# A macaron block (FFN, feature attention, FFN) on one core: ones filled in place, q and k moved by pairs of heads, division by four heads, a zero-padded projection, and a new order on every engine

## The diff under test

- The constant 1/16 is no longer moved by two DMAs from a small tile; GpSimd fills `qk_packed` with it, by slot and pair of heads (8 fills of 1024 elements a row), and the moves of q and k overwrite three rows of four.
- q and k are moved by pairs of heads: 48 DMAs of half the size for 24. The columns of `wqk` are laid out to suit.
- The division takes four heads: 8 calls for 16.
- The projection is kept in two copies, each with zeros in the other half's rows (two more fills). Ten of the 32 heads (0, 1, 2, 3, 7, 10, 11, 17, 23, 26) use `feature_product_padded`, which runs over 128 rows in place of 64.
- `w1` is loaded on SyncE's queue as all else but `b1`, and the order of loads is new.
- The order of calls on all engines, and the PSUM bank that each uses, are new. The starts are shown below.

```diff
+            def set_ones(slot, p):
+                nc.gpsimd.memset(qk_packed[:, slot, 2 * p:2 * p + 2, :].bitcast(F32), 1.0 / HD).then_inc(ones_set[p], 1)
+            def set_padding(s):
+                nc.gpsimd.memset(proj_padded[:, s, :, :].bitcast(F32), 0.0).then_inc(padding_set, 1)
-            def set_sixteenth():
-                nc.gpsimd.memset(sixteenth[:, :], 1.0 / HD).then_inc(sixteenth_set, 1)
...
-            def move_qk(c, g, term):
+            def move_qk(c, p, term):
+                g, half = divmod(p, 2)
                 source, ready = (qk_lo, qk_lo_ready) if term == LO_HI else (qk_hi, qk_hi_ready)
                 wait(sp, ready, 2 * c + g + 1)
-                wait(sp, feat_sum, HEADS * (c - 2) + HALF * (g + 1) if c >= 2 else 0)
-                sp.dma_start(qk_packed[term::TERMS, c % 2, g * HALF:(g + 1) * HALF, :].bitcast(F32),
-                             source[:, g, :].bitcast(F32)).then_inc(qk_moved[g], 16)
+                if c < 2:
+                    wait(sp, ones_set[p], c + 1)
+                else:
+                    wait(sp, feat_sum, HEADS * (c - 2) + 2 * (p + 1))
+                sp.dma_start(qk_packed[term::TERMS, c % 2, 2 * p:2 * p + 2, :].bitcast(F32),
+                             source[half * KROWS:(half + 1) * KROWS, g, :].bitcast(F32)).then_inc(qk_moved[p], 16)
...
             load_x(0)
             load_x(1)
+            load_w1()
             load_wqkv()
-            load_w2()
+            load_wout()
             load_x(2)
             load_b2()
-            load_wout()
+            load_w2()
+            load_proj(1, HI_LO)
+            load_proj(1, HI_HI)
             load_x(3)
...
-            move_ones(0)
-            move_ones(1)
...
+            def feature_product_padded(n):
+                c, h = divmod(n, HEADS)
+                wait_packed(n)
+                for s in range(2):
+                    mm = pe.matmul(wide[n % 2][:, s, :], proj_padded[:, s, h, :], qk_packed[:, c % 2, h, :],
                                    start=True, stop=True)
                 mm.then_inc(feat_sum, 1)
...
             pe.wait_ge(ident_set, 1)
-            turn_normed(0, 0, 0, 1, GA)
-            warm_up(GB)
-            turn_weights(GC)
-            for _ in range(2):
-                warm_up(GB)
-            turn_normed(0, 0, 1, 2, GA)
-            turn_normed(0, 1, 0, 1, SO)
-            for _ in range(5):
-                warm_up(GB)
-            turn_normed(0, 1, 1, 2, SO)
-            turn_normed(0, 2, 0, 1, W0A)
-            for _ in range(2):
-                warm_up(GB)
-            turn_b1(W0B)
-            turn_normed(0, 2, 1, 4, W0A)
-            up_high(0, 0, 0, GB)
+            for _ in range(7):
+                warm_up(GA)
+            turn_b1(GB)
+            turn_normed(0, 0, 0, 2, GC)
+            warm_up(GA)
+            turn_weights(SO)
+            warm_up(GA)
+            pe.wait_ge(b1_ready, 1)
+            up_high(0, 0, 0, GB)
...
             def divide(m, bank):
-                c, p = divmod(m, PAIRS)
-                sums = bank[:, 0:2 * NB * VW].rearrange("p (h j w) -> p h j w", h=2, j=NB)
-                wait(dve, mixed, m + 1)
+                c, p = divmod(m, 2)
+                sums = bank[:, 0:HALF * NB * VW].rearrange("p (h j w) -> p h j w", h=HALF, j=NB)
+                wait(dve, mixed, 2 * (m + 1))
...
-            find_mask()
-            find_own_block()
+            set_rows()
             norm_stats(0, 0)
             norm_stats(0, 1)
-            norm_apply(0, 0, 0, 1)
+            norm_apply(0, 0, 0, 2)
+            w1_low()
...
             set_minus_half()
+            set_ones(0, 0)
             clear_identity()
             set_identity()
+            set_ones(1, 0)
+            set_padding(0)
             reciprocal_root(0, 0)
+            set_ones(0, 2)
             reciprocal_root(0, 1)
-            set_sixteenth()
+            set_padding(1)
+            halve_b2()
+            add_b2_to_x(0)
             reciprocal_root(0, 2)
```

More of the change, by code:

```diff
@@ L122, in macaron_kernel @@
         v_ones_set = sem("v_ones_set")
-        sixteenth_set = sem("sixteenth_set")
+        ones_set = [sem(f"ones_set{p}") for p in range(PAIRS)]
         w1_hi_ready = sem("w1_hi_ready")
@@ L284, in _ @@
             move_qk(0, 1, LO_HI)
+            move_qk(0, 2, HI_HI)
+            move_qk(0, 2, HI_LO)
+            move_qk(0, 2, LO_HI)
+            move_qk(0, 3, HI_HI)
+            move_qk(0, 3, HI_LO)
+            move_qk(0, 3, LO_HI)
             move_qk(1, 0, HI_HI)
@@ L290, in _ @@
             move_qk(1, 1, LO_HI)
+            move_qk(1, 2, HI_HI)
+            move_qk(1, 2, HI_LO)
+            move_qk(1, 2, LO_HI)
+            move_qk(1, 3, HI_HI)
+            move_qk(1, 3, HI_LO)
+            move_qk(1, 3, LO_HI)
             move_qk(2, 0, HI_HI)
@@ L296, in _ @@
             move_qk(2, 1, LO_HI)
+            move_qk(2, 2, HI_HI)
+            move_qk(2, 2, HI_LO)
+            move_qk(2, 2, LO_HI)
+            move_qk(2, 3, HI_HI)
+            move_qk(2, 3, HI_LO)
+            move_qk(2, 3, LO_HI)
             move_qk(3, 0, HI_HI)
@@ L302, in _ @@
             move_qk(3, 1, LO_HI)
+            move_qk(3, 2, HI_HI)
+            move_qk(3, 2, HI_LO)
+            move_qk(3, 2, LO_HI)
+            move_qk(3, 3, HI_HI)
+            move_qk(3, 3, HI_LO)
+            move_qk(3, 3, LO_HI)
             store(0)
@@ L414, in mix @@
                 c, h = divmod(n, HEADS)
-                first = (n % 2) * NB * VW
+                first = (n % HALF) * NB * VW
                 for t in range(NT):
@@ new lines, in _ @@
+            warm_up(GA)
[3 more added lines that the diff above has]
+            up_high(0, 0, 0, GB)
+            up_high(0, 0, 1, W0A)
+            pe.wait_ge(xn_lo[0], 1)
+            up_high(0, 0, 2, GC)
+            up_low(0, 0, 0, GB)
+            up_high(0, 0, 3, W0B)
+            turn_normed(0, 1, 0, 1, W1A)
+            up_low(0, 0, 1, W0A)
+            warm_up(GA)
+            up_low(0, 0, 2, GC)
+            turn_normed(0, 1, 1, 2, W1A)
@@ new lines, in _ @@
+            pe.wait_ge(hidden_ready[0], 1)
+            ffn_down(0, 0, 0, 1, GB)
+            up_low(0, 0, 3, W0B)
+            ffn_down(0, 0, 1, 3, GB)
+            up_high(0, 1, 0, GA)
+            up_high(0, 1, 1, GC)
+            up_low(0, 1, 0, GA)
+            up_high(0, 1, 2, W1B)
+            up_low(0, 1, 1, GC)
+            turn_normed(0, 2, 0, 1, W0A)
+            pe.wait_ge(xn_lo[0], 2)
+            up_high(0, 1, 3, W1A)
+            up_low(0, 1, 2, W1B)
+            turn_normed(0, 2, 1, 2, W0A)
@@ new lines, in _ @@
+            up_high(0, 2, 2, GB)
+            ffn_down(0, 1, 3, 4, GA)
+            turn_normed(0, 3, 0, 1, W0B)
+            up_low(0, 2, 0, GC)
+            turn_normed(0, 3, 1, 2, W0B)
+            up_high(0, 2, 3, W1B)
+            up_low(0, 2, 1, SO)
+            up_low(0, 2, 2, GB)
+            up_low(0, 2, 3, W1B)
+            turn_normed(0, 3, 2, 3, W0B)
+            pe.wait_ge(x1_ready, 2)
+            ffn_down(0, 2, 0, 1, GA)
+            turn_normed(1, 0, 0, 1, GC)
+            ffn_down(0, 2, 1, 2, GA)
@@ new lines, in _ @@
+            turn_normed(1, 0, 1, 2, GC)
+            turn_normed(0, 3, 3, 4, W0B)
+            turn_normed(1, 1, 0, 2, SO)
+            ffn_down(0, 2, 2, 3, GA)
+            qk_product(0, 0, GB)
+            pe.wait_ge(xn_hi[1], 1)
+            v_product(0, GC)
+            pe.wait_ge(xn_hi[1], 2)
+            qk_product(0, 1, SO)
+            ffn_down(0, 2, 3, 4, GA)
+            pe.wait_ge(qk_lo_ready, 1)
+            turn_normed(0, 4, 0, 1, GB)
+            pe.wait_ge(v_ready, 1)
+            up_high(0, 3, 0, GC)
@@ L523, in _ @@
+            up_low(0, 3, 0, GC)
+            turn_normed(0, 4, 1, 2, GB)
+            up_high(0, 3, 1, W1A)
+            turn_normed(0, 4, 2, 3, GB)
+            up_low(0, 3, 1, W1A)
+            pe.wait_ge(x1_ready, 3)
+            up_high(0, 3, 2, GA)
+            pe.wait_ge(xn_lo[0], 3)
             pe.wait_ge(xn_lo[0], 4)
-            up_high(0, 3, 1, GB)
-            up_low(0, 3, 1, GB)
+            feature_product_padded(0)
+            turn_normed(0, 4, 3, 4, GB)
             pe.wait_ge(hidden_ready[0], 13)
-            up_high(0, 3, 2, SO)
@@ L547, in _ @@
-            turn_normed(1, 2, 0, 1, GA)
-            ffn_down(0, 3, 3, 4, GB)
-            turn_normed(1, 2, 1, 4, GA)
+            feature_product_padded(3)
+            turn_normed(1, 2, 0, 2, GA)
+            ffn_down(0, 3, 3, 4, SO)
+            up_high(0, 4, 0, GC)
+            turn_normed(1, 2, 2, 3, GA)
+            up_low(0, 4, 0, GC)
+            turn_normed(1, 2, 3, 4, GA)
             pe.wait_ge(xn_lo[0], 5)
-            score_pair(0, GC)
+            score_pair(0, GB)
             pe.wait_ge(feat_ready, 3)
@@ L589, in _ @@
             pe.wait_ge(hidden_ready[0], 18)
-            mix_pair(3, GB)
+            mix_pair(2, SO)
+            pe.wait_ge(scores_out, 3)
+            score_pair(3, GB)
+            pe.wait_ge(attn_ready, 1)
```

(230 more changed lines are left out.)

644 lines of the change are left out of this document (239 added, 405 removed).

## The program it belongs to

```python
x = x + 0.5 * ffn(layernorm(x), W1, b1, W2, b2)
x = x + attn(layernorm(x), w_qkv, w_out, b_out, proj)
x = x + 0.5 * ffn(layernorm(x), W1, b1, W2, b2)          # x: (4, 512, 128) f32

def ffn(h, W1, b1, W2, b2):                               # 128 -> 512 -> 128
    return relu(h @ W1 + b1) @ W2 + b2

def attn(x, w_qkv, w_out, b_out, proj):                   # 8 heads of 16, blocks of 32 tokens
    q, k, v = to_blocks(split(x @ w_qkv.T))
    qp = elu(einsum('bhcsd,hdf->bhcsf', q, proj)) + 1.0    # 128 features
    kp = elu(einsum('bhcsd,hdf->bhcsf', k, proj)) + 1.0
    num = einsum('bhcsf,bhcfd->bhcsd', qp, einsum('bhcsf,bhcsd->bhcfd', kp, v))
    z = 1.0 / (einsum('bhcsf,bhcf->bhcs', qp, kp.sum(axis=3)) + 1e-8)
    return from_blocks(num * z[..., None]) @ w_out.T + b_out
```

## Where the time went without the edit

| | |
|---|---|
| median of 2 runs | 125.93 us (125.92 to 125.93) |
| profiled execution: its own time | 126.91 us |
| span in the trace | 125.1 us |
| granted TensorE clock | 1.00 |
| busy TensorE / weight loads | 112.2 us (90%) / 90.0 us (72%) |
| busy VectorE / ScalarE / GpSimd | 93.2 (74%) / 79.0 (63%) / 58.6 us (47%) |
| chain that ended last, by engine | DVE 22%, POOL 18%, issue 18%, PE 17%, DMA 11%, ACT 9% |

### One profiled run, no edit

The page is one execution under the profiler, slowest core; times in us unless marked ns, Lnnn a source line. Parts: engine busy times, 40 slices in busy tenths (PEclk is TensorE's granted clock), DMA queues, the critical chain, the costliest instruction groups (busy, mean ns, idle before and its releaser), DMA issues.

```text
span 125.1 us, 4517 instructions
## 1 busy us (share of the span) xinstructions
PE 112.2 (90%) x1889; PEld 90.0 (72%) x1889; DVE 93.2 (74%) x258; ACT 79.0 (63%) x125; POOL 58.6 (47%) x90
## 2 busy tenths in 40 slices
PE   0069999999899997899999999989999999999991
PEld 0058999778588665577686667667877978979990
DVE  1549866719667999698999999999888984496311
ACT  4002473676498797698857996996897817324560
POOL 2147966796599034900563940029930390236000
PEclk9999999999999999999999999999999999999999
DMA  3980013797900036400041600544000003002022
GB/s 81 286 239 3 0 40 93 103 187 219 343 10 5 0 139 223 155 0 5 5 185 72 251 9 0 193 162 158 5 0 5 5 0 89 0 0 84 10 92 71
DMA packets 10651, 11.03 MB, mean 88 GB/s; under 512 B 772, under 2 KB 6920, under 8 KB 10632
## 3 DMA queue, kind: packets, MB, share of 16 engines
q1 hardware_dynamic: 10480, 10.49, 27.0%
q10 hardware_dynamic: 152, 0.26, 0.8%
HBM read 2.36 MB, written 1.05 MB: 27 GB/s over the span
## 4 chain that ended last, share of the span: by engine, by line
DVE 22%; POOL 18%; issue 18%; PE 17%; DMA 11%; ACT 9%; SPq 3%; POOLq 0%; DVEq 0%; ACTq 0%
DVE feat L1065 9%; DMA qk_packed<-qk_lo 6%; ACT expo L846 6%; POOL rstd L1273 6%; POOL xn L1289 5%; DMA x_in<-in_L_attn_x_dram 4%; DVE stats L1029 3%; PE wide L363 3%; PE wide L395 2%; POOL v_blocks L1328 2%; PE G L363 2%; POOL x_bout L1293 2%; POOL x_b L1316 2%; DVE mean_var L1033 2%; PE SO L375 2%
## 5 line engine op out<-in xcount | busy, mean ns | idle before, releaser
L1065 DVE SCALAR_TENSOR_TENSOR feat<-expo,wide 128x1024 f32<-128x1024 f32 x32 | 38.1, 1216 | 4.9 <-ACT expo L846 4.7
L846 ACT ACTIVATE expo<-wide,minus_one 128x1024 f32<-128x1024 f32 x32 | 35.1, 1119 | 5.8 <-PE wide L395 5.4
L1273 POOL TENSOR_TENSOR rstd<-var_eps,minus_half 128x4 f32<-128x4 f32 (+1 forms) x15 | 13.4, 894 | 43.8 <-DVE minus_mean L1037 43.8
L830 ACT ACTIVATE hidden<-G,b_cols 128x512 f32<-128x512 f32 (+1 forms) x22 | 13.2, 603 | 9.5 <-PE G L352 9.5
L395 PE MATMUL wide<-qk_packed,proj_packed 64*128 64x512 f32 x64 | 13.9, 472 | 2.2 <-DMA qk_packed<-qk_lo 2.0
L319 PE MATMUL G<-ident,xn 128*128 128x128 f32 x40 | 9.2, 293 | 7.4 <-DVE xn L1048 7.2
L363 PEld LDWEIGHTS G<-w,hidden 128*128 128x128 f32 x112 | 14.1, 192 | 1.1 <-issue 0.5
L363 PE MATMUL G<-w,hidden 128*128 128x128 f32 x112 | 14.9, 276 | 0.0
L1328 POOL TENSOR_SCALAR v_blocks<-v_rows,own_block 128x544 f32<-128x544 f32 x16 | 12.4, 786 | 5.0 <-ACT v_rows L841 5.0
L319 PEld LDWEIGHTS G<-ident,xn 128*128 128x128 f32 x40 | 5.2, 142 | 10.0 <-issue 7.7
L820 ACT CAST xnT_hi<-G 128x512 fp32r<-128x512 f32 (+1 forms) x7 | 3.7, 529 | 12.6 <-PE G L319 12.5
(11 more groups left out here) (120 smaller groups left out, 233.6 us busy)
## 6 DMA issues: line engine op xcount, KB each, us to landing
qk_packed<-qk_hi SPq DMA_DIRECT2D x16, 256.0 KB, 3.1
qk_packed<-qk_lo SPq DMA_DIRECT2D x8, 256.0 KB, 3.0
qk_packed<-sixteenth SPq DMA_DIRECT2D x2, 512.0 KB, 8.3
x_in<-in_L_attn_x_dram SPq DMA_DIRECT2D x3, 256.0 KB, 5.4
out_dram<-x SPq DMA_DIRECT2D x3, 256.0 KB, 2.3
proj_rows<-in_L_attn_proj_dram SPq DMA_DIRECT2D x6, 64.0 KB, 2.3
w<-in_L_ffn_W_dram ACTq DMA_DIRECT2D x1, 256.0 KB, 3.6
x_in<-in_L_attn_x_dram SPq DMA_DIRECT2D x2, 128.0 KB, 3.7
```

Of the source, the lines that this page charges most:

```text
L830: nc.scalar.activation(hidden[f][:, i, cols(unit)], narrow(bank, unit), ACT.Relu, bias=b1_cols[:, i:i + 1]).then_inc(hidden_ready[f], 1)
L846: nc.scalar.activation(expo[:, n % 2, :, :], wide[n % 2][:, :, :], ACT.Exp, bias=minus_one[:, 0:1]).then_inc(exp_done, 1)
L1065: nc.vector.scalar_tensor_tensor(out=feat[:, n % 4, :, :], in0=expo[:, n % 2, :, :], scalar=1.0, in1=wide[n % 2][:, :, :], op0=ALU.min, op ...
L1273: nc.gpsimd.tensor_tensor(rstd[k][:, at], var_eps[k][:, at], minus_half[:, 0:unit[2]], ALU.pow).then_inc(rstd_ready[k], 1)
```

## Measured

The edit saved 5.2% of the run time.

The changed kernel takes 120.89 us in the median of 11 runs (119.12 to 121.78), against 126.6 us (125.7 to 127.44) for the kernel before in the same sessions. The ratio is 0.948, with a 95% interval of 0.943 to 0.954. By the medians that is 5.7 us, by the ratio 6.6 us. The profiled execution took 121.18 us, with a span of 119.4 us against 125.1.

A forecast was written before the change was run, and what follows sets the result against it. The prediction took TensorE to bound the kernel once fed, with VectorE the second limit in the middle. Its terms: 125.9 - 2.5 (start) - 0.8 (division) - 0.7 (moves) + 0.7 (fills) = 122.6 us, range 119.5 to 126.3.

The forecast's parts named there:

- earlier start of TensorE: At the kernel's start: first FFN product at 9 us instead of 13.88, behind one unit of x; 2.5 us gained.
- lighter VectorE in the middle: In the middle: eight divisions for sixteen save 2.5 us of VectorE work, of which about 0.8 us reaches the end.
- smaller moves: At TensorE's 2.0 us of waits for q and k: moves by pairs take away about 0.7 us.
- fills on GpSimd: Ten fills add about 10 us on GpSimd, two or three among the early reciprocal roots: 0.7 us lost.
- the discount: At the start: of 5 us gained, some 2.5 stay, for about 2 us of turns still due and unit 1 late.
- ones' DMAs: Late in the start: the ones no longer take two DMAs, which were not waited for, so no gain was counted.
- The slower way: Fills and 24 extra moves delay roots and first features per chunk, TensorE starves: about 128 us; slower by over 2%: 0.11.

## Afterwards

### Why the prediction was right, and where its terms were off

The forecast was 122.6 us, a gain of 2.6%, from an earlier start of TensorE (2.5 us), a lighter VectorE in the middle (0.8), smaller moves (0.7), against fills on GpSimd (0.7). It was measured at 120.89 us against 126.6, ratio 0.948 (0.943 to 0.954). The direction and the main cause were right and the time is inside the range of 119.5 to 126.3. The gain is 1.7 times the one forecast by the medians (5.7 for 3.3 us) and twice by the ratio (5.2% for 2.6%). That the sum came as near as this is partly luck, since two of its errors point opposite ways: in the traces the start gave 6.5 us where 2.5 were forecast, and the stretch of the heads, which was to lose 1.5 us (0.8 and 0.7), grew by 1.5.

**The main cause is the earlier start of TensorE.** Before, its first FFN product stood at 13.88 us, behind the turns of three units and behind ten warm-ups, all of them run from 7.14 us on, when the first unit of x had come. (The forecast counted ten instructions of 2.16 us; there are 20, and they are busy for 4.5 us.) After, seven warm-ups run from 2.43 us, before the first turn of x at 6.05 us, and the product of the first unit comes at 7.57 us. TensorE's busy time in the first ten us rises from 2.75 to 7.50 us; in the whole span it is the same within 1.1 us (112.2 and 111.1). With 24 warm-ups more ahead of this product, which put it at 13.40 us, and with every part of the change kept, the kernel took 127.17 us: the whole gain gone (ratio 1.002, 0.996 to 1.007). With the new order and its early start kept and the four parts undone (ones in place, moves by pairs, division by four heads, padding) it took 122.72 us (ratio 0.973, 0.965 to 0.980). So the start is needed for all of the gain, but in this order it doesn't keep all of it by itself: the first min/max came as early without the parts, while the stretch of the heads, from the first min/max to the end of the last, took 68.4 us, against 65.7 us before and 67.2 us with them.

**The term that was mis-sized most is the start's.** I had put the first product at 9 us and then taken half of the 5 us away, for turns that were still to be done and for a second unit that comes late. The product came 1.4 us earlier than that, and next to nothing was taken away in the end: first FFN product 6.3 us earlier, first q product 5.0, first feature product 6.6, first min/max 6.5, last VectorE instruction 5.8. The turns were paid again: from the first FFN product to the first q product TensorE was busy for 12.23 of 12.53 us before and for all of 13.80 us after. That took 1.3 us of the lead. On the way on to the first feature product it was busy for 6.64 of 7.26 us before and for all of 5.70 us after. Over both ways together TensorE did 0.6 us more work and lost 0.9 us of idle time, which is the part of the account that the discount had left out. Behind the start, TensorE was busy for 66.6 of the 69 us between 28 and 97 us before, and without a gap from 100 to 110 us; a shift of the start found nothing that took it up, and holding it back by 5.8 us cost 6.3. I had read the full stretches myself, and did not draw their consequence for the discount. Not every lead of the first product lasts, though: with the four parts undone it came at 6.77 us, 0.8 us earlier still, and the first q product only 0.1 us earlier (21.26 for 21.37 us).

Part of the way from the q product to the first feature product (7.3 us before, 5.7 after) is also order. Before, the two DMAs of ones were issued at 20.97 us and took 8.3 us each, and the last move of q and k that the first head needs, issued at 29.65 us, took 3.88 us. With the moves still by four heads but the ones' DMAs issued at 10.40 us (the new order with the four parts undone), that move was issued at 24.20 us and its product came at 27.05, so that it landed within 2.85 us. The forecast put the ones' DMAs at nothing, since they were not waited for. Nothing did wait for them, but the move that was waited for landed about a microsecond later with them just ahead. That they were the reason is not shown: the reading rests on the traces of two kernels which differ in more than this, and no run had the ones' DMAs late in the new order.

**The middle.** I gave the division 0.8 us and smaller moves 0.7 us. With the division by two heads put back alone the kernel took 122.84 us (1.9 us more by the medians, 3.1 by the ratios), with moves by four heads alone 122.52 us (1.6 or 2.4 us more), but with all parts undone only 1.8 us more (3.1 by the ratios). Put back singly, each costs more than its term. The forecast took 2.5 us of VectorE work for the division, and the rows show 3.6; it let 0.8 of them reach the end. But the costs don't add up: undoing the rest must give something back. One thing that may is seen in the traces: two copies with zeros cost VectorE 3.4 us of packing ahead of the low part of the first q and k, where one copy took 1.3 us before. Padding was not undone by itself, so its own worth stays open. The heads' stretch as a whole grew, from 65.7 to 67.2 us, and with all parts undone it was 68.4 us. So in the traces the middle did not get shorter against the kernel before, as the forecast had it; the parts keep more of the start's gain in the new order. What in the new order makes the heads longer stays open.

**Fills on GpSimd.** I took 0.7 us for them. The eight fills of ones are 7.6 us of GpSimd, and with them gone and the DMAs back the kernel took 120.98 us, 0.1 us from the change (medians; four executions, from 118.48 us). So the term is 0 as far as these medians tell, and not because GpSimd has much room: it is busy for 66.9 of 119.4 us. The fills do cost something at the start: one of them stands ahead of the identity that the warm-ups need, which comes 0.9 us later for it (2.43 for 1.54 us), but at the first q product only 0.1 us of that was left.

**The shared queue** I had left out. With w1 back on ScalarE's queue, x was used 1.3 us later and the first min/max came 1.4 us later, but the time was 121.34 us, 0.45 us more by the medians and 2.0 us by the ratios (0.964, 0.953 to 0.974), so its worth at the end isn't settled.

The slower way that I had named, about 128 us by late roots and starved products, did not come: the first root started earlier than before (4.28 for 5.65 us), and TensorE waited 1.5 us for the moves where it had waited 2.0.

### What to carry to other kernels

When the engine that bounds a kernel is full from its first real product to its last, the time is close to its first product's time plus its work: look at what stands ahead of that product (warm-ups that could run while the input travels, turns of later units, a load beside the one that is waited for). Work that only moves behind the product is paid there, so count it against the idle time that it fills, and don't discount beyond that unless a row shows a gap. Follow a lead past the first product before you count on it: here 6.3 us lasted, and 0.8 us were gone at the first q product. In a fixed order that is fitted so tightly, the costs of single parts can't be summed. A transfer that nobody waits for may still count if it is issued right ahead of one that somebody does.

### What the runs showed of the hardware

VectorE can stand still beside GpSimd. On the path to the first q product before, two scalings of 128 elements a row, 335 ns each at their fastest, took 1.73 us together while GpSimd added a bias (timeline of the kernel before):
```profile
23.56 1.73 DVE L1048 TENSOR_SCALAR xn<-x,minus_mean,rstd 128x128 f32<-128x128 f32 x2 [0.81 <-POOL rstd L1273]
23.93 2.50 POOL L1293 TENSOR_TENSOR x_b<-x_in,b_half 128x512 f32<-128x512 f32 x2
```
The eight of this form took 706 ns in the mean before and 360 after. The Trainium skill, page "SBUF — State Buffer", section "SBUF: two separate sides", says that VectorE and GpSimd share a pair of ports under an exclusive lock: a GpSimd instruction and a VectorE instruction in a mode that uses both of its pairs (or with two SBUF inputs, beside a GpSimd instruction that reads SBUF) exclude each other, and the one that comes second waits for the other's whole instruction. No run here shows which mode VectorE was in; the durations agree: the longest scaling took 1333 ns, its own 335 plus most of one addition's 1.25 us. It is seen beside the new fills too: an operation on two columns, 169 ns in the mean before, took 1.08 us right beside a fill and ended with it:
```profile
15.47 1.08 DVE L1061 TENSOR_SCALAR var_eps<-mean_var 128x2 f32<-128x2 f32 x1
...
15.57 0.95 POOL L1370 MEMSET qk_packed<- 128x1024 f32 x1
```

Two queues did not bring two loads sooner: with w1 on ScalarE's queue beside x on SyncE's, x was used at 4.32 and 4.52 us; with w1 behind x on one queue at 3.04 us (2.98 us in the run with the order alone). The Trainium skill, page "DMA: Bandwidth & Descriptors", section "Issuing engines are not separate DMA queues", has the DMA engines common to both issuers; these runs agree.

Moves of the same 128 KB landed in 2.3 to 3.6 us in the trace after, with all loads from HBM issued long before. At chunk 1's first head it was 3.63 us there and 2.32 us in the run with ones by DMA, whose trace was of its fastest execution, at 118.48 us. What makes this difference was not looked into.
